# Finishing the previous block's rows ahead of the attention's normalisation on VectorE

**Profiler page.** How to read it: one execution, slowest core, us unless ns; L and a number is a source line. 1 busy time by engine, 2 the same in 40 slices (tenths; PEclk the granted TensorE clock), 3 DMA queues, 4 the chain that set the end, 5 groups by cost and what they waited for, 6 DMA issues and landing times.

```text
span 553.9 us, 10509 instructions
## 1 busy us (share of the span) xinstructions
PE 530.5 (96%) x4277; PEld 356.5 (64%) x4277; DVE 336.0 (61%) x600; ACT 262.7 (47%) x432; POOL 228.5 (41%) x210
## 2 busy tenths in 40 slices
PE   6898789999999999999999999999999999999995
PEld 4765576656765676657665677567665766667773
DVE  6888887667873557435953576355743575354215
ACT  3657457853564155534652356415643465233231
POOL 2412140274545545544745455454624474020002
PEclk9978899999999999999999999999999999999998
DMA  8948410201103021301212121202130121000101
GB/s 279 411 149 307 151 41 1 78 1 39 58 25 114 0 76 40 117 1 40 77 49 69 37 60 45 93 2 73 43 116 0 44 72 40 1 1 1 38 1 38
DMA packets 19759, 39.20 MB, mean 71 GB/s; under 512 B 3488, under 2 KB 4096, under 8 KB 19072
## 3 DMA queue, kind: packets, MB, share of 16 engines
q1 hardware_dynamic: 17200, 33.03, 17.3%
q0 software_dynamic: 1792, 4.33, 2.8%
q10 hardware_dynamic: 720, 1.18, 0.6%
HBM read 32.93 MB, written 5.60 MB: 70 GB/s over the span
## 4 chain that ended last, share of the span: by engine, by line
PE 79%; DVE 7%; DMA 4%; issue 3%; POOL 3%; ACT 2%; DVEq 0%; POOLq 0%; SPq 0%; ACTq 0%
PE bank L1476 27%; PE bank L1466 27%; PE bank L1433 7%; PE bank L1514 7%; PE bank L1374 4%; DMA dn_raw<-in_down 3%; PE bank L1232 1%; DVE up_raw L909 1%; PE bank L1278 1%; POOL stage L432 1%; DVE sq_hl L1010 1%; PE bank L1420 1%; PE bank L1240 1%; PE bank L1413 1%; DVE rz L945 1%
## 5 line engine op out<-in xcount | busy, mean ns | idle before, releaser
L1010 DVE TENSOR_TENSOR sq_hl<-sqr,sq_hl 128x512 f16<-128x512 f32 x64 | 54.5, 852 | 101.7 <-ACT sq_hl L551 101.7
L1476 PE MATMUL bank<-up_raw,sq_hl 128*128 128x512 f16 (+1 forms) x510 | 110.3, 367 | 0.5 <-DVE up_raw L909 0.5
L671 ACT ACTIVATE relu<-bank 128x512 f32<-128x512 f32 x64 | 38.0, 594 | 134.7 <-PE bank L1466 134.7
L439 POOL TENSOR_TENSOR ph<-stage,ph 128x512 f16<-128x512 f32 x48 | 60.6, 1263 | 86.6 <-ACT stage L634 86.5
L1476 PEld LDWEIGHTS bank<-up_raw,sq_hl 128*128 128x128 f16 x510 | 49.2, 98 | 51.7 <-issue 1.7
L1466 PE MATMUL bank<-xt,dn_raw 128*128 128x256 f16 x576 | 70.8, 273 | 0.0
L432 POOL TENSOR_TENSOR stage<-lnc,stage 128x512 f32<-128x512 f32 x48 | 65.0, 1369 | 7.0 <-DMA stage<-tok_max 6.8
L1466 PEld LDWEIGHTS bank<-xt,dn_raw 128*128 128x128 f16 x576 | 55.8, 98 | 8.0 <-issue 1.7
L633 ACT ACTIVATE ph<-stage 128x512 f16<-128x512 f32 x48 | 30.0, 626 | 51.3 <-DVE stage L936 51.3
L425 POOL TENSOR_TENSOR yt_hl<-yn,yt_hl 128x512 f16<-128x512 f32 x15 | 17.3, 1155 | 77.1 <-ACT yt_hl L551 77.1
L936 DVE SCALAR_TENSOR_TENSOR stage<-bank,inv,stage 128x512 f32<-128x512 f32 x48 | 35.8, 745 | 20.9 <-PE bank L1374 20.9
(11 more groups left out here) (256 smaller groups left out, 810.3 us busy)
## 6 DMA issues: line engine op xcount, KB each, us to landing
stage<-tok_max SPq DMA_DIRECT2D x48, 256.0 KB, 3.3
up_raw<-in_up SPq DMA_DIRECT2D x4, 1024.0 KB, 15.3
dn_raw<-in_down SPq DMA_DIRECT2D x2, 2048.0 KB, 13.3
out_rows<-fin SPq DMA_DIRECT2D x14, 256.0 KB, 2.0
ex_raw<-in_proj_t ACTq DMA_DIRECT2D x4, 256.0 KB, 4.6
dn_raw<-in_wq SPq DMA_DIRECT2D x1, 1024.0 KB, 8.9
dn_raw<-in_wk SPq DMA_DIRECT2D x1, 1024.0 KB, 10.6
ph<-in_wv SPq DMA_DIRECT2D x1, 1024.0 KB, 12.9
```

The lines of the kernel that those rows point to most:

```text
L439: nc.gpsimd.tensor_tensor(ph[:, 1, pr, :], stage[:, i % STAGES], ph[:, 0, pr, :], ALU.subtract).then_inc(s_pl, 1)
L671: nc.scalar.activation(relu[:, n % 2], psU[n % 2][:, :], ACT.Relu, scale=2.0 ** -(XSHIFT + RSHIFT)).then_inc(s_relu, 1)
L1010: nc.vector.tensor_tensor(sq_hl[:, n % RING, 1], sqr[:, n % 2], sq_hl[:, n % RING, 0], ALU.subtract).then_inc(s_sl, 1)
L1476: last = mm(dst, sq_hl[:, n % RING, h, t], dn_w(2 * i + half_, b)[:, cols], start=i == 0 and half_ == 0 and h == b, stop=i == UNITS - 1 an ...
```

**Old kernel.**

| what | value |
|---|---|
| median of 3 runs | 555.93 us (555.72 to 556.98) |
| the profiled execution, its time | 555.72 us |
| its span on the core | 553.9 us |
| granted TensorE clock, mean | 0.984 |
| PE busy | 530.5 us (96%) |
| DVE busy | 336.0 us (61%) |
| ACT busy | 262.7 us (47%) |
| POOL busy | 228.5 us (41%) |

**Computes.**

```python
h = rms_norm(rms_norm(emb_table[x]) @ proj.T)              # 2048 x 512
z = layernorm(h)
q, k, v = z @ Wq + bq, z @ Wk + bk, z @ Wv + bv            # 16 heads of 32
probs = softmax(q @ k.T * 32 ** -0.5 + causal)
h = h + (probs @ v) @ Wo + bo
z = layernorm(h)
logits = z @ gate_w                                        # 8 experts
routing = top_k(logits, 2).sum()
y = square(relu(z @ up_w)) @ down_w + (z @ expert_weight) * routing   # inner size 2048
h = h + (y - mean(y)) * rsqrt(var(y) + 1e-5) * ln_gamma + ln_beta
```

**Modification.** In blocks 1 to 7 the two `finish` operations (one for each tile of the block before) move from unit 3, behind `low_square(3)`, `add_counts(5)` and `add_counts(6)`, to unit 2, behind `low_square(2)`. In the same edit `normalise(0, a)` now stands below them, so that in blocks 1 to 6 the order in unit 2 is `add_counts(4)`, `low_square(2)`, two times `finish`, `normalise(0, a)`. No operation is added or taken away, and no other engine's program changes.

```diff
--- before.py
+++ after.py
@@ -1175,17 +1175,17 @@
                         low_x(0, a, psX)
                         low_x(1, a, psS)
                     low_square(i, g)
-                    if more and i == 2:
-                        normalise(0, a)
                     if i == 0:
                         shared_sum(0, before)
                         shared_sum(1, before)
                     if i == 1:
                         for j in range(TILES):
                             finish_scaled(j, before)
-                    if i == 3:
+                    if i == 2:
                         for j in range(TILES):
                             finish(j, before)
+                    if more and i == 2:
+                        normalise(0, a)
                     if i in (4, 5):
                         expert_rows(i - 4, g)
                     if more and i == 6:
```

**Effect.** Change in run time: +1.0%.

| | before | after |
|---|---|---|
| median of 7 runs each | 555.93 us (555.15 to 557.22) | 561.67 us (559.77 to 564.12) |
| ratio after / before | | 1.010, 95% interval 1.0076 to 1.0124 |
| profiled execution: time, span | 555.72, 553.9 us | 563.98, 561.9 us |
| waits of TensorE for `add_counts`, whole span | 0.6 us | 6.5 us |
| granted TensorE clock, mean | 0.984 | 0.986 |

A forecast was written before the change was run, and what follows sets the result against it. The prediction took TensorE to set the pace mid-kernel, waiting only for VectorE's addition of counts. Its terms, 4.2 + 0.7 + 0.1 + 0.6 = 5.6 us of loss, gave 561.5 us, range 558.0 to 563.8 us.

The forecast's parts named there:

- The cause: Two finishing operations, 1.41 us, moved ahead of `normalise(0)` delay the sixth addition of counts, for which TensorE's seventh score product waits.
- the earlier rows: Finished rows leave a unit earlier, which no wait of TensorE asks for; no time put down.
- Moved by 1.41 us, the addition holds TensorE for as long again: At the seventh score product, the sixth addition's delay of 1.41 us passes whole to TensorE in blocks already waiting 0.19 us.
- 3 x 1.41 = 4.2 us: Loss at the seventh score product in the three blocks that already wait for the addition: 4.2 us.
- 0.7 + 0.1 us: Two blocks with 1.07 us of slack lose 0.34 us each, 0.7 us; the sixth block loses 0.1 us.
- the stretches of VectorE: VectorE steps stretch around the division, and the finishing operations may be caught in turn: 0.6 us added in all.
- The other side: Division runs at 0.69 us instead of 1.67 us: about 556.9 us, or no change; chance of same within 0.2% 0.06.

**Why the prediction was right in the time and where a step of it failed.**

**The cause, which held.** The move costs time because two VectorE operations of the previous block, 1.41 us together, come ahead of the sixth addition of counts, for which TensorE's seventh score product waits in each of six blocks. With the move the kernel took 561.67 us instead of 555.93 us, and TensorE's waits for this addition rose from 0.6 to 6.5 us. With the same move but the addition put ahead of the two operations, it took 555.89 us and the waits were gone. What costs is the time by which the addition is late. In the profiled execution of the changed kernel it comes from two things together: the moved operations and the stalls that GpSimd's work puts on VectorE there. With the move as it is and GpSimd's subtractions held back until the normalisation was done, the kernel took 555.70 us, again without a wait.

**That the earlier rows cost nothing held.** The prediction put nothing down for the rows that leave a unit earlier: with the stores released at the old place the kernel stayed at 562.22 us. Nor did it matter on which side of the normalisation the operations stood: behind it they gave 561.58 us.

**"Moved by 1.41 us, the addition holds TensorE for as long again" failed in four blocks of six.** The prediction took 3 x 1.41 = 4.2 us for the three blocks that waited 0.19 us before, and 0.7 + 0.1 us for the three with slack. The addition in fact came later by 1.33, 1.34 and 0.23 us in the first three and by 1.67, 2.77 and 1.95 us in the last three. The first two are the forecast delay, a little short of 1.41 us because the two operations push what stands behind them by 1.32 us from start to start; the other four are not. By the distance between the sixth and seventh products the first three lost 2.9 us more than before and the last three 3.6 us. One term was too high and the other too low by a factor of more than four, and only the errors together gave a sum near the measured one. These 6.5 us are of one execution at the slow end, whose span has 1.5 us more ahead of the blocks; that the sum, 5.6 us, met the 5.7 us between the medians within 0.1 us was luck.

**What was mis-sized: the stretches of VectorE.** VectorE operations took longer than their own length beside GpSimd's work. The prediction gave that 0.6 us in all, as a small addition to a fixed delay. The stretches decide whether there is a delay at all. In every block of both kernels the low half of the square, the VectorE operation just ahead of the moved pair or of the division, starts 1.75 or 1.76 us ahead of the sixth score product. From there to the end of the sixth addition VectorE needed 5.33 us in the three tight blocks before, those that waited 0.19 us, and 3.96 or 3.97 us in the other three; after the change 6.66, 6.67, 5.56, 5.63, 6.72 and 5.91 us; and with the move in place but GpSimd held back 4.73 us in every block, with no wait. TensorE asks for the addition about 5.0 us after that start, in the sixth block about 4.75 us (estimates from 1.76 us and the unhindered distances of 3.27 and 3.05 us between the products). So the move alone leaves the addition at most 0.3 us of slack, and what GpSimd adds beyond that is lost.

In the kernel before, the three tight blocks had the division's second step at 1.56 to 1.67 us and the low half of the square at 1.65 to 1.75 us; in the blocks with slack they took 0.69 us and at most 1.25 us. The rows of the kernel before show the difference in the division's step, one block of each kind, first in the timeline of GpSimd:

```profile
277.59 1.16 POOL L439 TENSOR_TENSOR ph<-stage,ph 128x512 f16<-128x512 f32 x1 [1.15 <-ACT stage L634]
...
397.65 1.36 POOL L439 TENSOR_TENSOR ph<-stage,ph 128x512 f16<-128x512 f32 x1 [1.54 <-ACT stage L634]
```

And the division's step on VectorE in the second of them:

```profile
397.30 0.69 DVE L945 SCALAR_TENSOR_TENSOR rz<-lnz,rz 128x512 f32<-128x512 f32 x1
```

In the tight block GpSimd's operation starts at 277.59 us, 0.04 us ahead of the division's step at 277.63 us, and VectorE's takes 1.67 us. In the other GpSimd starts 0.35 us behind, VectorE's takes its 0.69 us and GpSimd's 1.36 us instead of 1.16 us. In both, the one that started second took longer. After the change the two finishing operations meet the same GpSimd work: the pair took 3.34, 2.30, 1.40, 1.40, 2.30 and 1.40 us in the six blocks. Where it took 1.40 us, TensorE waited 0.42 to 0.98 us; elsewhere 1.52 to 1.58 us. Where the pair took 2.30 us, the low half of the square ahead of it made up the rest, 1.73 and 1.79 us.

**The other side.** As the strongest way to no loss the prediction named that the stretch of the division goes away. That happened in part in the third block: the step took 0.93 us instead of 1.67 us, and the addition was late by only 0.23 us. In the first two blocks the step did fall to 0.69 us, but nothing was gained, since the finishing operations took the stalls over: the addition was late by 1.33 and 1.34 us all the same. With the stalls removed by holding GpSimd back, the whole loss was gone, 555.70 us. (By its own terms that way adds up to 4.2 - 3 x 0.98 = 1.3 us, about 557.2 us and not the 556.9 us given.)

The Trainium skill, "SBUF — State Buffer", section "Who interferes with whom", says that a VectorE instruction with two inputs in SBUF and a GpSimd instruction that reads SBUF exclude each other, the one that comes second standing still until the first is through, while a VectorE instruction with one SBUF input is not touched outside the modes that use both ports. The traces agree: the finishing pair with both inputs in SBUF took 3.34 us beside GpSimd and 1.41 us alone, and an operation with one input in PSUM kept its 0.68 us beside GpSimd.

**What stays open.** Why a block falls on one or the other side is, judging by the starting times, a matter of a few tenths of a microsecond between a transfer, ScalarE and GpSimd, and it differs from kernel to kernel: with the stores held, the waits were 0.61, 1.59, 0.25, 1.58, 0.38 and 1.81 us. No run here fixed these starting times one by one. The traces are of one execution of each kernel; how the stalls fell in the others, from 559.77 to 564.12 us for the changed kernel, is not shown. Nor was the kernel before run with GpSimd held back.

**What to carry to other kernels.**

Before moving an operation on an engine that works in order, look for the one result behind it that the bottleneck engine waits for, and measure its slack block by block; the operation may pass everything else, as here, where putting one 0.74 us addition ahead of 1.41 us of moved work took the whole loss away. Then check whether the slack itself is made of own lengths or of stalls: where the same instruction shows 0.69 us in one block and 1.67 us in the next, the neighbour engine's operation that runs at that moment belongs in the sum. Work that nobody is waiting for can be kept out of such a stretch with one wait, and that may be worth as much as a new order.

**What the runs showed of the hardware that was not expected.**

- A VectorE operation of 128x512 with both inputs in SBUF, 0.74 us alone, took 1.65 and 1.76 us when a GpSimd operation had started 0.16 us or less ahead of it. An operation that reads PSUM and SBUF kept its length beside GpSimd: in the changed kernel with the addition of counts put first, the product with the sums in PSUM started at 160.35 us, while GpSimd ran from 160.23 to 161.45 us, and took 0.68 us (timelines of GpSimd, then of VectorE):

```profile
160.23 1.22 POOL L439 TENSOR_TENSOR ph<-stage,ph 128x512 f16<-128x512 f32 x1 [1.01 <-ACT stage L634]
```

```profile
160.35 0.68 DVE L943 TENSOR_TENSOR lnz<-bank,rz 128x512 f32<-128x512 f32 x1
```

- Which of the two engines is stretched turned on whether GpSimd's operation started 0.04 us ahead of VectorE's or 0.35 us behind it, and through it on 1 us of VectorE's time in one and the same place of the program.
- TensorE's waits of up to 1.6 us left its clock alone: the granted clock over the span was 0.986 with them and 0.984 before, and from 140 to 550 us it was 1.00, the level of 2.4 GHz, in both.
- The idle time recorded ahead of a matmul, 0.19 us, stood for 0.36 us of delay, as the distance between two products showed.
